# GpSimd rotates the second window of a local tile behind VectorE's inverse root of the norms

### What is the reference?

```python
qkv = shift_token(x) @ wqkv
q, k, v = split(qkv)                        # 8 heads of 64
q = l2norm(q) * qs;  k = l2norm(k) * ksc    # t / ||t|| by token and head
q = q * cos * scale + rotate_half(q) * sin * scale
k = k * cos / scale + rotate_half(k) * sin / scale
o = local_attention(q, k, v)                # windows of 128, one window back
x = x + o @ wo
x = x + (a * gelu(g)) @ w2 + b2             # a, g = layernorm(shift_token(x)) @ w1 + b1
```

### Which lines change?

GpSimd gets one more wait. In a tile with two windows, ahead of window 1's rotation, it waits for the last step of the tile's root on VectorE (`v_rn` reaches `2 * t + 2` there). The wait on the same count that stands behind both rotations stays. Nothing else changes: the instructions and their order on every engine are the same.

```diff
                 for i in wins:
+                    if len(wins) == 2 and i == 1:
+                        pool.wait_ge(v_rn, 2 * t + 2)
                     pool.wait_ge(a_qk, win(t, i) + 1)
                     after(pool, v_add, win(t, i))
                     src = qk[:, i].rearrange("p (h f d) -> p h f d", f=2, d=LD // 2)
```

### Where does the old version spend its time?

The page is one execution under the profiler, slowest core; times in us unless marked ns, Lnnn a source line. Parts: engine busy times, 40 slices in busy tenths (PEclk is TensorE's granted clock), DMA queues, the critical chain, the costliest instruction groups (busy, mean ns, idle before and its releaser), DMA issues.

```text
span 875.4 us, 10982 instructions; the slowest of 8 cores (869.8 to 875.4 us)
## 1 busy us (share of the span) xinstructions
PE 746.9 (85%) x3882; PEld 313.9 (36%) x3882; DVE 524.6 (60%) x846; ACT 480.4 (55%) x1006; POOL 153.9 (18%) x172
## 2 busy tenths in 40 slices
PE   4797977885979897999979688878997989899988
PEld 2354544532444321333423123223333433333434
DVE  6674688778935477875454876667777463521201
ACT  1554632421536544776653455566774555889672
POOL 2112432032310204110002201231111002411000
PEclk9998999795989996999999979999999999999989
DMA  6667568303120301546413030643303020420000
GB/s 200 217 187 203 164 182 145 50 1 61 19 42 1 49 0 7 133 71 100 79 65 80 1 61 1 84 85 79 49 1 49 1 37 13 85 49 2 1 0 25
DMA packets 37085, 58.60 MB, mean 67 GB/s; under 512 B 6375, under 2 KB 25191, under 8 KB 35747
## 3 DMA queue, kind: packets, MB, share of 16 engines
q1 hardware_dynamic: 31798, 43.87, 24.7%
q0 software_dynamic: 2064, 10.88, 4.6%
q10 hardware_dynamic: 3168, 3.15, 1.2%
HBM read 46.03 MB, written 11.80 MB: 66 GB/s over the span
## 4 chain that ended last, share of the span: by engine, by line
PE 62%; DVE 20%; ACT 10%; issue 5%; DMA 2%; SPq 1%; POOL 0%; ACTq 0%; DVEq 0%
PE ps L774 13%; PE ps L762 11%; DVE maxima L1396 9%; PE ps L738 7%; PE ps L928 7%; PE ps L826 6%; ACT arena L1122 4%; PE ps L941 4%; PE ps L863 2%; PE ps L896 2%; PE ps L887 2%; PE ps L875 2%; DMA b<-in_b 1%; PE ps L859 1%; PE ps L844 1%
## 5 line engine op out<-in xcount | busy, mean ns | idle before, releaser
L1396 DVE TENSOR_REDUCE maxima<-ps 128x2 f32<-128x1024 f32 x256 | 310.5, 1223 | 157.2 <-PE ps L738 156.2
L1122 ACT ACTIVATE arena<-ps 128x512 f32<-128x512 f32 x512 | 276.5, 600 | 179.3 <-PE ps L762 177.7
L762 PE MATMUL ps<-q_stage,k_stage 99*128 99x512 bf16 x512 | 164.7, 399 | 26.0 <-ACT arena L1122 14.0
L738 PE MATMUL ps<-k_max,q_max 64*128 64x512 bf16 x512 | 105.8, 412 | 47.6 <-DVE maxima L1396 37.5
L774 PE MATMUL ps<-arena,v_stage 128*32 128x512 f32 x1024 | 141.8, 627 | 0.0
L762 PEld LDWEIGHTS ps<-q_stage,k_stage 99*128 99x128 bf16 x512 | 35.7, 98 | 180.1 <-ACT arena L1122 93.9
L637 POOL TENSOR_TENSOR arena<-arena,tab 128x256 f32<-128x256 f32 x48 | 33.9, 735 | 308.5 <-issue 187.9
L826 PE MATMUL ps<-wqkv,xT 128*128 128x512 f32 x148 | 77.4, 650 | 6.5 <-issue 2.4
L738 PEld LDWEIGHTS ps<-k_max,q_max 64*128 64x128 bf16 x512 | 24.8, 94 | 144.4 <-DVE maxima L1396 90.4
L676 POOL TENSOR_TENSOR e_sb<-e_sb,rsum 128x512 f32<-128x512 f32 x38 | 39.4, 1038 | 167.4 <-DVE rsum L1488 167.4
L928 PE MATMUL ps<-e_sb,w 128*128 128x256 f32 (+3 forms) x240 | 60.8, 397 | 2.0 <-ACT e_sb L1178 2.0
(11 more groups left out here) (148 smaller groups left out, 742.5 us busy)
## 6 DMA issues: line engine op xcount, KB each, us to landing
k_stage<-k_parts SPq DMA_DIRECT2D x96, 128.0 KB, 5.7
k_parts<-k_stage SPq DMA_DIRECT2D x16, 384.0 KB, 3.6
k_max<-k_parts SPq DMA_DIRECT2D x48, 128.0 KB, 5.7
v_in<-v_tiles SPq DMA_DIRECT2D x16, 256.0 KB, 6.4
k_stage<-in_x ACTq DMA_DIRECT2D x6, 512.0 KB, 5.3
wqkv<-in_wqkv POOLq DMA_DIRECT2D x2, 1536.0 KB, 11.5
w<-in_w POOLq DMA_DIRECT2D x2, 1364.0 KB, 9.5
v_tiles<-v_in SPq DMA_DIRECT2D x4, 512.0 KB, 4.4
```

Of the source, the lines that this page charges most:

```text
L738: ins = mm(ps[:, bank + rg, :], q_max[r, hg % 2, hp, w * P:w * P + P], k_max[r, hp, ch * CQ:ch * CQ + CQ], start=True, stop=True)
L762: mm(ps[:, score_bank(hg, jt, h), :], k_stage[0:KALL, k % RING, h, at:at + P], q_stage[0:KALL, hg % 2, h, :], start=True, stop=True).then_ ...
L1122: nc.scalar.activation(probs[:, e % PROBS, :], ps[:, score_bank(hg, jt, h), :], ACT.Exp).then_inc(a_exp, 1)
L1396: v.tensor_reduce(maxima[:].rearrange("p (r x) c -> p r x c", r=2)[:, :, hp * QW + w, ch:ch + 1], ps[:, bank:bank + 2, :], AX.X, ALU.max). ...
```

### How long did it take before?

| | |
|---|---|
| time, median of 3 runs | 879.5 us (877.83 to 879.74) |
| the profiled execution: time, span of its slowest core | 877.25 us, 875.4 us |
| spans of the 8 cores | 869.8 to 875.4 us |
| mean granted TensorE clock, by core | 0.940 to 0.947 |
| busy: PE, DVE, ACT, POOL | 85%, 60%, 55%, 18% |
| chain that ended last: PE, DVE, ACT | 62%, 20%, 10% |

### What happened to the run time?

Run time went down by 1.1%.

The change makes the kernel faster: 868.6 us median (865.3 to 872.2) against 878.7 us, a ratio of 0.989 with a 95% interval of 0.986 to 0.992. (Both are medians of four runs.)

The account below looks back on a forecast made before the run. VectorE's instruction order was taken as the limit where the change acts. Tile terms of about -11 us, plus half to two thirds of 6 us of clock, made -15: from 879.5 to 864.5 us, between 860 and 873.

Parts of the forecast that it names:

- 3.8 us on each of these two roots: Fourth and fifth tile: the root no longer runs beside the second window's rotation, a gain of 3.8 us each.
- 3 us of clock in each tile: TensorE behind the stalls of the fourth and fifth tile: about 3 us lost in each to a granted clock of 0.50.
- half to two thirds of it: Share taken of the 6 us of clock, gained if the short stall left in fourth and fifth tile leaves the clock up.
- The third tile's 2.0 us: Third tile's root: it pays two steps of 1.2 us beside the rotation; moving the rotation gains 2.0 us.
- The second tile: Second tile: nothing, or up to 1 us worse, since VectorE's copies and products follow at once and meet the rotation.
- the way to the other side: Late rotation slows SBUF products, delaying key product and transposes 1 to 2 us per tile; about 882 us; slower 0.03.
- The sixth tile: Sixth tile: about 2.5 us gained; its root delays pieces of the maxima that the next group's scores wait for.
- the seventh: Seventh tile: nothing, or up to 1 us worse, since VectorE's copies and products follow at once and meet the rotation.

### Why was the prediction right, and where it missed?

- **What made the kernel faster: the eight small steps of the inverse root no longer run beside GpSimd's rotation.** They took 5.55 us in the fourth and fifth tile, and take 1.76 us in every tile after the change. While VectorE is in the root it reduces no maxima, and TensorE, whose order has the next score product for the maxima in it, stands still; that wait fell from 4.34 to 0.55 us. The prediction said so, and put 3.8 us on each of these two roots; 3.79 us were won in each. With the rotation of these two tiles made once more at the old place, and still once behind the root, the kernel took 880.9 us instead of 868.6: it is the work beside the root that costs, and not when the rotation is done.
- **The clock behind the stall gave more, 4.8 us beside 7.6.** Before, TensorE was granted half its full clock (1.2 for 2.4 GHz) for 10 to 14 us behind each of the two stalls, and took 9.78 us for 32 matmuls there; after, at full clock, 7.77 us for the same ones. From the fourth tile's root to the sixth's the eight cores went from 249.3 to 236.9 us in the mean; 7.6 of these 12.4 us are the roots. The prediction counted 3 us of clock in each tile and then took only half to two thirds of it, 3 to 4 us of 6; 4.8 us came in the mean, and 5.7 us on the six cores that kept no half clock there. Its 3 us were in part luck: they came from counts of matmuls of unlike sizes, over 11 us of a half clock that lasted up to 13.7. Nine sums of a constant tile, 4.23 us in all, put on VectorE ahead of the root in each of the two tiles with GpSimd idle, brought the half clock back and cost 13.5 us for 8.5 us of work. So in these tiles the half clock comes with the stall, and needs no GpSimd work beside the root.
- **The two tiles carry the whole gain.** With the wait in the fourth and fifth tile alone the kernel took 866.5 us (against 878.3 for the kernel before, run beside it), no longer than with it in all six tiles with two windows (868.6).
- **The third tile's 2.0 us: a wrong term.** The prediction booked the shorter root as gain, because the rotation would run beside reductions of maxima, which it does not slow. In this tile VectorE's product by the norms and its sum for the rotation come within the 5.3 us of the rotation. They grew from 0.68 to 1.29 and from 1.22 to 2.05 us, which took back 1.5 of the 2.0 us. The clock then stayed at half for 20.5 us instead of 10.2, and the stretch to the next tile's root grew from 128.6 to 130.9 us in the mean. The third tile's wait alone gave 879.1 us, a ratio of 1.001. Why the longer half clock follows is not shown: TensorE's stall there shrank, from 4.71 to 2.63 us. The runs show only that it came on every core with the wait in this tile, and on one or two of eight in each kernel without it (two more in one of them had been at half clock for over 90 us when they came there).
- **The second tile: priced at no loss or up to 1 us, and it cost 4.0 us in the mean and 7 on half of the cores.** The prediction's reason was VectorE's products meeting the rotation; the step that it left out of this price is the order on GpSimd. Window 0's key product stands behind window 1's rotation there; it moved 3 us, and TensorE's wait ahead of the transposes that need it grew from 2.6 to 4.5 us. Half of the cores then got 13.7 us more of half clock (0.62 granted from 125 to 139 us on one of them, against 1.00 on another) and took 97 us instead of 90 to the next root. The prediction had this mechanism as the way to the other side, at 1 to 2 us in every tile. It came at 1.9 us here; in the third and seventh tile TensorE waited 0.4 and 0.6 us for this product, and in the other tiles with two windows not at all. With the wait in the second tile alone the kernel took 882.2 us, a ratio of 1.004.
- **The sixth tile** was put at 2.5 us and gave 2.9 in the mean (172.2 to 169.3 us; its root fell by 2.8 us); **the seventh** at none, and the stretch from its root to the end stayed at 125.4.
- **The sum.** 15 us were forecast (the terms make 14 to 15), 10.0 measured, two thirds. By cores: 15.3 us won in three stretches, 6.3 given back in the second and third tile, which the prediction had as 1 to 2 us of gain. And the time is that of the slowest core: in the profiled executions the spans run from 856.6 to 870.3 us after the change, the longest on a core with the longer half clock in the second tile, and from 869.8 to 875.4 before.

The Trainium skill, "SBUF — State Buffer", section "Who interferes with whom", states that VectorE and GpSimd share one pair of SBUF ports as an exclusive lock, that a VectorE instruction with two SBUF inputs contends with a GpSimd instruction that reads SBUF, and that one with at most one SBUF input outside the two-port modes, and a reduction on this chip, does not. The traces agree: beside the rotation the steps of the root with two SBUF inputs took 0.65 to 0.66 or 1.18 to 1.20 us instead of 0.19, the product 1.29 for 0.68, the sum 2.05 for 1.22, while reductions from PSUM kept 1.22 us, the sum of squares, a reduction from SBUF, its 1.21 us (third tile of before, at 194.4), and a subtraction with one input in PSUM took 0.69 us, as without GpSimd (second tile after, at 110.4). The root's first step, a tensor_scalar with one SBUF input, was lengthened as well, to 0.58 or 1.18 us for 0.18; no run here tells which mode it ran in.

### What carries over to other kernels?

A chain of tiny dependent VectorE steps beside a run of long GpSimd instructions is a bad pairing: here each step that met the rotation waited out one GpSimd instruction, six of the eight in the fourth tile, so 1.8 us became 5.6. Move the long work behind the chain only where reductions, or other work that does not collide, follow it on VectorE; where products from SBUF follow, or where another engine waits for something queued behind the moved work, the gain is given back. And look at the granted clock behind each stall before and after: a stall of some 4 us of TensorE cost about 3 us more in clock here, and a wait lengthened from 2.6 to 4.5 us went with 7 us on half the cores. The length of a stall alone did not foretell it: in the third tile a stall cut from 4.7 to 2.6 us was followed by twice the half clock.

### What was not expected of the hardware?

- Steps are lengthened to the end of the GpSimd instruction that runs. In the third and fourth tile of before each long step ends 0.03 to 0.06 us behind the end of a product: beside the products of 0.72 to 0.76 us the steps took 0.58 to 0.66 us, beside those of 1.27 us they took 1.18 to 1.20, for 0.19 alone. The collision cuts both ways: in the second tile after the change the four products of the rotation took 3.62 us instead of the 2.76 of the fourth tile.
- Cores of one execution with the same stall (4.48 and 4.47 us) were granted the clock differently behind it: 1.00 and 0.62 from 125 to 139 us. In this execution the eight spans lie 13.7 us apart, against 5.6 in the profiled execution of before; in the other three executions of the change they lie 6.6 to 8.9 us apart, and in executions of before run beside the experiments mostly 2.7 to 9.3.
